# A 3x3 convolution with aligned row pairs, full tables for the own pair and 64x64 blocks in the array's four corners for the neighbouring ones

## What was changed

An output pair is now rows 2k and 2k+1. Both take input rows 2k-2 and 2k-1, one whole input pair: these products (3 taps x 3 products) stay full 128x128 ones. Row 2k-3, the second row of the pair before (64 partitions), goes into output row 2k alone, and row 2k, the first of the pair after, into output row 2k+1 alone: each is a 64x64 product. For even output columns the two go to output partitions 0-63 and 64-127, for odd ones the two halves of the output are swapped, by a full table whose column blocks are shifted by 64, so that the four products of one tap use four different corners of the array. The buffers hold 10 pairs instead of 9, the last pair, which wraps round to the start, is prepared apart, and the separate row 0 goes. For half of the groups VectorE adds in one instruction of 128 partitions instead of two of 64, and ScalarE copies out with one instruction instead of two.

```diff
-            def conv_group(dst, u, kk0, count, j):
-                taps = [(tap, pr, w3, src) for tap in range(3) for pr in range(2)
-                        for w3, src in ((conv_hi, NH), (conv_lo, NH), (conv_hi, NL))]
-                for i, (tap, pr, w3, src) in enumerate(taps):
...
-                    t = pe.matmul(dst, w3[:, pr * 3 + tap, :], src[u][:, kk0 + pr:kk0 + pr + count, jj, p0:p0 + P],
-                                  start=i == 0, stop=i == len(taps) - 1)
+            CONV = [(tap, w, src) for tap in range(3) for w, src in ((0, NH), (1, NH), (0, NL))]
+            def taken(src, u, rows, k0, count, tap, j):
...
+                return src[u][rows, k0:k0 + count, jj, p0:p0 + P]
+            def same_pair(dst, u, k0, count, j, first, last):
+                for i, (tap, w, src) in enumerate(CONV):
+                    t = pe.matmul(dst, conv_both[w][0][:, tap, C * j:C * j + P], taken(src, u, slice(0, P), k0 + 1, count, tap, j),
+                                  start=first and i == 0, stop=last and i == 8, skip_group_check=True)
+                return t
+            def next_pairs(dsts, u, k0, count, first, last):
+                for i, (tap, w, src) in enumerate(CONV):
+                    for j in range(2):
+                        even, odd = (slice(0, C), slice(C, P)) if j == 0 else (slice(C, P), slice(0, C))
+                        pe.matmul(dsts[j][even], conv_both[w][1][C:P, tap, :], taken(src, u, slice(C, P), k0, count, tap, j),
+                                  start=first[j] and i == 0, stop=last[j] and i == 8, skip_group_check=True)
+                        t = pe.matmul(dsts[j][odd], conv_both[w][1][0:C, tap, :], taken(src, u, slice(0, C), k0 + 2, count, tap, j),
+                                      start=first[j] and i == 0, stop=last[j] and i == 8, skip_group_check=True)
+                        if i == 8 and last[j]:
+                            t.then_inc(s_cv, 1)
             def conv(b, n):
                 c, m = n // 4, n % 4
                 if m == 0:
-                    pe.wait_ge(s_cp, b * 17 + c + 1)
-                pe.wait_ge(s_rs, (b * 16 + c) * 4 + m + 1)
-                past(pe)
-                conv_group(bank(m), c % 2, 4 * (m // 2), 4, m % 2).then_inc(s_cv, 1)
+                    pe.wait_ge(s_cp, b * 16 + c + 1)
+                if m % 2 == 0:
+                    pe.wait_ge(s_rs, (b * 16 + c) * 4 + m + 2)
+                    past(pe)
+                    same_pair(bank(m), c % 2, 4 * (m // 2), 4, 0, True, False)
+                    next_pairs((bank(m), bank(m + 1)), c % 2, 4 * (m // 2), 4, (False, True), (True, False))
+                else:
+                    same_pair(bank(m), c % 2, 4 * (m // 2), 4, 1, False, True).then_inc(s_cv, 1)
...
-                    if b is not None and h == HALVES:
-                        first_row(b)
...
-                act.activation(ost[s % 2][:, :, 1, m % 2, :], src[:, :, 0, :], ACT.Copy)
-                act.activation(ost[s % 2][:, :, 0, m % 2, :], src[:, :, 1, :], ACT.Copy).then_inc(s_oc, 1)
+                act.activation(ost[s % 2][:, :, :, m % 2, :], src, ACT.Copy).then_inc(s_oc, 1)
...
+                act.activation(NH[1][:, 8, :, 2:130], X[:, 127 * PAIR:128 * PAIR].rearrange("p (j n) -> p j n", n=P),
+                               ACT.Copy, scale=rs).then_inc(s_w, 1)
...
-                dve.scalar_tensor_tensor(dst[0:C], src[0:C], bias2[0:C, :], X4[0:C, k0 + 2:k0 + 9:2, :], ALU.add, ALU.add)
-                dve.scalar_tensor_tensor(dst[C:P], src[C:P], bias2[C:P, :], X4[C:P, k0:k0 + 7:2, :],
-                                         ALU.add, ALU.add).then_inc(s_rs, 1)
+                near = X4[:, k0:k0 + 7:2, :]
+                if m % 2 == 0:
+                    dve.scalar_tensor_tensor(dst, src, bias2[:], near, ALU.add, ALU.add).then_inc(s_rs, 1)
+                else:
+                    dve.scalar_tensor_tensor(dst[0:C], src[C:P], bias2[0:C, :], near[0:C], ALU.add, ALU.add)
+                    dve.scalar_tensor_tensor(dst[C:P], src[0:C], bias2[C:P, :], near[C:P], ALU.add, ALU.add).then_inc(s_rs, 1)
...
-                    pool.tensor_copy(buf[u][:, 0, :, :], buf[1 - u][:, 8, :, :])
-                    t = pool.tensor_copy(buf[u][:, 1:9, 1, 0:1], buf[u][:, 1:9, 1, 129:130])
+                    pool.tensor_copy(buf[u][:, 0:2, :, :], buf[1 - u][:, 8:10, :, :])
+                    t = pool.tensor_copy(buf[u][:, 2:10, 1, 0:1], buf[u][:, 2:10, 1, 129:130])
```

More of the change, by code:

```diff
@@ L47, in sem @@
             return ctx.enter_context(nc.semaphore(name))
-        X = sb("X", [P, NPX + PAIR])
-        R1 = sb("R1", [P, 129 * C])
+        X = sb("X", [P, NPX])
+        R1 = sb("R1", [P, 8400])
         SCR = sb("SCR", [P, 7680])
@@ L156, in fused_layers @@
         OH = [[SCR[:, 2048 + 256 * i + P * t:2048 + 256 * i + P * (t + 1)] for t in range(2)] for i in range(3)]
[L158 to L164, removed]
+        NH = [R1h[:, 2600 * u:2600 * (u + 1)].rearrange("p (k j n) -> p k j n", j=2, n=130) for u in range(2)]
+        NL = [R1h[:, 5200 + 2600 * u:7800 + 2600 * u].rearrange("p (k j n) -> p k j n", j=2, n=130) for u in range(2)]
+        ost = [R1[:, 5200 + 1024 * u:6224 + 1024 * u].rearrange("p (k r j o) -> p k r j o", r=2, j=2, o=C) for u in range(2)]
+        res = [R1[:, 7248:7760], R1[:, 7760:8272], SCR[:, 6656:7168], SCR[:, 7168:7680]]
+        pair0 = R1[:, 8272:8400]
+        conv_both = [(t.rearrange("p k n -> p (k n)")[:, 0:576].rearrange("p (t n) -> p t n", n=192),
+                      t.rearrange("p k n -> p (k n)")[:, 576:768].rearrange("p (t n) -> p t n", n=C))
+                     for t in (conv_hi[:], conv_lo[:])]
         s_const = sem("constants_loaded")
@@ L253, in fused_layers @@
         s_out = [sem(f"output_stored{u}") for u in range(2)]
-        s_e = sem("row0_step")
-        s_eout = sem("row0_stored")
+        s_w = sem("wrapped_pair_ready")
         block = ctx.enter_context(nc.Block())
@@ L348, in store @@
                 past(sp)
-                nr = 7 if s == HALVES - 1 else 8
-                sp.dma_start(o_rows[b][:, 8 * s + 1:8 * s + 1 + nr, :],
-                             ost[s % 2].rearrange("p k r j o -> p (k r) (j o)")[:, 0:nr, :]).then_inc(s_out[s % 2], 16)
+                sp.dma_start(o_rows[b][:, 8 * s:8 * s + 8, :],
+                             ost[s % 2].rearrange("p k r j o -> p (k r) (j o)")).then_inc(s_out[s % 2], 16)
             def halves_of(a, b):
@@ L360, in halves_of @@
                         store(b, h - 1)
-                    if b is not None and h == HALVES:
-                        sp.wait_ge(s_e, b * 5 + 5)
-                        past(sp)
-                        sp.dma_start(o_rows[b][:, 0:1, :], edge_t.rearrange("p (r n) -> p r n", r=1)).then_inc(s_eout, 16)
                     if a is not None and 2 <= h + 1 < HALVES:
@@ L369, in halves_of @@
                 if b is not None:
-                    sp.wait_ge(s_eout, 16 * (b + 1))
-                    past(sp)
                     for u in range(2):
@@ L420, in place @@
                         sp.dma_start(LQ[u][q][0:C, :], XL[u][rows, :]).then_inc(s_hl[u], 16)
-                sp.wait_ge(s_pad, 2 * b + 1)
+                sp.wait_ge(s_pad, 3 * b + 1)
                 past(sp)
@@ L468, in analyse @@
                 t.then_inc(s_wa, 1)
-            def conv_group(dst, u, kk0, count, j):
-                taps = [(tap, pr, w3, src) for tap in range(3) for pr in range(2)
-                        for w3, src in ((conv_hi, NH), (conv_lo, NH), (conv_hi, NL))]
-                for i, (tap, pr, w3, src) in enumerate(taps):
-                    col = j - (tap + 1)
-                    jj = col % 2
-                    p0 = 2 + (col - jj) // 2
-                    t = pe.matmul(dst, w3[:, pr * 3 + tap, :], src[u][:, kk0 + pr:kk0 + pr + count, jj, p0:p0 + P],
-                                  start=i == 0, stop=i == len(taps) - 1)
-                return t
+            CONV = [(tap, w, src) for tap in range(3) for w, src in ((0, NH), (1, NH), (0, NL))]
+            def taken(src, u, rows, k0, count, tap, j):
+                col = j - (tap + 1)
+                jj = col % 2
+                p0 = 2 + (col - jj) // 2
+                return src[u][rows, k0:k0 + count, jj, p0:p0 + P]
[3 more added lines that the diff above has]
+                                  start=first and i == 0, stop=last and i == 8, skip_group_check=True)
+                return t
+            def next_pairs(dsts, u, k0, count, first, last):
[8 more added lines that the diff above has]
+                            t.then_inc(s_cv, 1)
             def conv(b, n):
@@ L497, in turn @@
                 t.then_inc(s_ct, 1)
[L499 to L510, removed]
             def halves_of(a, b):
@@ L800, in image @@
                 past(pe)
-                tables = [table[:, i, :] for i in range(6) for table in (conv_hi, conv_lo)]
-                for i, table in enumerate(tables):
```

(56 more changed lines are left out.)

## The computation

```python
def _L3_conv_ref(x, kernel, bias):
    B, H, W, C = x.shape
    O, I, kh, kw = kernel.shape
    p = (kh - 1) // 2
    Hp, Wp = (H + 2 * p, W + 2 * p)
    ...                                  # of = product of the rfft2 of x and of the kernel, over C
    out = jnp.fft.irfft2(of, s=(Hp, Wp))
    out = jnp.roll(out, shift=(2 * p, 2 * p), axis=(-2, -1))
    out = out[:, :, p:p + H, p:p + W]
    out = out + bias
    return jnp.transpose(out, (0, 2, 3, 1))

def _gn(v, G=32, eps=1e-5):
    ...                                  # mean and variance over height, width and 2 channels
    return ((g - m) / jnp.sqrt(s + eps)).reshape(v.shape)

x = x + _L0_conv_ref(_gn(x), ...)        # wavelet mixing, dense, gelu
x = x + _L1_conv_ref(_gn(x), ...)        # Fourier modes
x = x + _L2_conv_ref(_gn(x), ...)        # nearest codebook entry
x = x + _L3_conv_ref(_gn(x), L3_conv_kernel, L3_conv_bias)
```

## The kernel as it stood

| | |
|---|---|
| time, median of 3 runs | 9274.84 us (9273.88 to 9286.91) |
| time of the profiled execution | 9281.76 us |
| its span | 9280.0 us |
| mean granted TensorE clock | 0.943 of full speed |
| PE busy | 8423.2 us (91%) |
| DVE busy | 7251.2 us (78%) |
| ACT busy | 5499.2 us (59%) |
| POOL busy | 2935.9 us (32%) |
| share of PE in the chain that ended last | 81%, of it 22% in the convolution's products (L478) |

### Profiler output for the unedited kernel

One profiled execution on the slowest core, in us unless ns is written; L12 is line 12 of the kernel. 1 busy time (PEld: TensorE's weight loads), 2 busy tenths in 40 slices (PEclk: granted clock), 3 DMA queues, 4 the chain that ended last, 5 costly groups with the idle time before them and its releaser, 6 DMA issues.

```text
span 9280.0 us, 200386 instructions
## 1 busy us (share of the span) xinstructions
PE 8423.2 (91%) x57424; PEld 4661.7 (50%) x57424; DVE 7251.2 (78%) x15959; ACT 5499.2 (59%) x9896; POOL 2935.9 (32%) x2756
## 2 busy tenths in 40 slices
PE   3789997899988998899988999899998899988999
PEld 2544455444564445644555445564455544555444
DVE  4779877797678976799767996679976798777984
ACT  2658536585366843678436783368834587355862
POOL 2324223242232422334223332224322243332420
PEclk7889999899989999899998999989999899998999
DMA  6112351123511234122441224312243122521212
GB/s 171 57 49 62 76 132 45 51 62 84 135 36 49 62 94 126 38 46 62 101 112 38 54 58 114 96 38 61 57 121 87 38 61 55 129 80 42 62 46 62
DMA packets 1178260, 683.85 MB, mean 74 GB/s; under 512 B 779520, under 2 KB 1044960, under 8 KB 1167072
## 3 DMA queue, kind: packets, MB, share of 16 engines
q1 hardware_dynamic: 1177312, 672.29, 27.8%
HBM read 295.36 MB, written 175.37 MB: 51 GB/s over the span
## 4 chain that ended last, share of the span: by engine, by line
PE 81%; DVE 6%; issue 5%; ACT 4%; DMA 2%; SPq 1%; DVEq 1%; POOL 1%; ACTq 0%; POOLq 0%
PE PS L478 22%; PE PS L774 11%; PE PS L747 11%; PE PS L750 9%; PE PS L761 5%; PE PS L707 4%; PE PS L583 3%; PE PS L457 3%; PE PS L496 2%; PE PS L466 2%; PE PS L614 2%; PE PS L566 1%; PE PS L714 1%; PE PS L656 1%; ACT PS L926 1%
## 5 line engine op out<-in xcount | busy, mean ns | idle before, releaser
L1392 DVE TENSOR_SCALAR_CACHE_REDUCE SCR<-PS 128x512 f16<-128x512 f32 x4096 | 2625.8, 688 | 46.2 <-PE PS L750 39.9
L1004 ACT ACTIVATE SCR<-PS,negsharp 128x512 fp8e4<-128x512 f32 x4096 | 2474.1, 694 | 0.1
L478 PE MATMUL PS<-R,conv_hi 128*128 128x512 f16 x6336 | 1957.7, 378 | 42.8 <-POOL R L1474 42.0
L747 PE MATMUL PS<-code_low,R 128*128 128x512 f16 x4096 | 1576.2, 385 | 44.6 <-DMA R<-R 38.3
L750 PE MATMUL PS<-code_top,R 97*128 97x512 f16 x4096 | 1569.6, 383 | 0.0
L478 PE MATMUL PS<-R,conv_lo 128*128 128x512 f16 x3168 | 1194.4, 378 | 0.0
L865 ACT ACTIVATE R<-PS 128x256 f32<-128x256 f32 x512 | 196.1, 383 | 1600.0 <-PE PS L496 1487.5
L1070 DVE BATCH_NORM_STATS2 bnst<-X 128x6 f32<-128x512 f32 x1536 | 1001.3, 685 | 50.9 <-ACT X L833 42.9
L478 PEld LDWEIGHTS PS<-R,conv_hi 128*128 128x128 f16 x6336 | 605.6, 96 | 756.2 <-issue 58.0
L1534 POOL TENSOR_TENSOR R<-X,tiny 128x1024 f16<-128x1024 f32 x240 | 454.3, 1893 | 1633.3 <-DMA R<-R 1633.3
L1012 ACT ACTIVATE R<-PS 128x512 int32<-128x512 int32 x1024 | 611.5, 597 | 403.6 <-PE PS L761 402.9
(11 more groups left out here) (180 smaller groups left out, 14473.0 us busy)
## 6 DMA issues: line engine op xcount, KB each, us to landing
R<-R SPq DMA_DIRECT2D x1536, 128.0 KB, 2.3
SCR<-x SPq DMA_DIRECT2D x512, 256.0 KB, 3.1
out<-R SPq DMA_DIRECT2D x248, 512.0 KB, 3.2
R<-mode_halves SPq DMA_DIRECT2D x48, 1024.0 KB, 4.8
SCR<-x SPq DMA_DIRECT2D x512, 64.0 KB, 2.7
row_bands<-SCR SPq DMA_DIRECT2D x120, 256.0 KB, 2.4
R<-row_bands SPq DMA_DIRECT2D x48, 512.0 KB, 7.1
SCR<-x SPq DMA_DIRECT2D x512, 32.0 KB, 2.5
```

Source lines behind the costliest of these rows:

```text
L478: t = pe.matmul(dst, w3[:, pr * 3 + tap, :], src[u][:, kk0 + pr:kk0 + pr + count, jj, p0:p0 + P], start=i == 0, stop=i == len(taps) - 1)
L747: pe.matmul(dst, LQ[c % 2][q][:, pix], code_low[:], start=True, stop=False)
L1004: act.activation(OH[k % 3][t2].bitcast(F8), bank(2 * (k % 3) + t2), ACT.Exp, bias=negsharp[:, k % 3, t2:t2 + 1], scale=SHARP, saturate=Fal ...
L1392: dve.tensor_scalar(sharp[n % 16], bank(2 * (k % 3) + t2), -SHARP, FAR, ALU.mult, ALU.min, accum_out=negsharp[:, k % 3, t2:t2 + 1]).then_i ...
```

## On the chip

Faster: a run takes 4.6% less time than it did.

| | before | after |
|---|---|---|
| time, median of 4 runs | 9277.14 us | 8849.53 us (8842.59 to 8851.23) |
| ratio, 95% interval | | 0.9536 (0.9519 to 0.9553) |
| span of the profiled execution | 9280.0 us | 8848.2 us |
| mean granted TensorE clock | 0.943 | 0.937 |
| PE busy | 8423.2 us | 7989.2 us |

A forecast was written before the change was run, and what follows sets the result against it. The prediction took TensorE as the bound of the convolution stage. From 9275 us it took 435 us for 256 halves and 24 for the first row, added 10 for wrapped pair and edges and 35 for waits: about 8860 us, range 8780 to 9020.

The forecast's parts named there:

- the only limit of the stage: Convolution with the next image's analysis: TensorE busy for all of 100 us, VectorE 74, ScalarE 34; TensorE stays the bound.
- The two splits combine: Quarter products: column groups and row groups, each seen overlapping separately, overlap together, so four quarters take about 0.23 us.
- The strongest counter-case: Quarters with different rows writing the same PSUM bank don't run together: about 9300 us; slower by over 0.2% given 0.11.
- The saving per half: Convolution half: quarters take 2.1 us in place of 4.0 us, less 0.18 us for switches; net 1.7 us.
- The cost of a change of form: Switching between a column-split and a full product on TensorE: 0.09 us, twice a half, 0.18 us.
- The sum: Whole kernel: 9275 - 435 - 24 + 10 + 35 = about 8860 us.
- The removed row 0: Separate first row of each image: dropping it saves perhaps 3 us an image, 24 us.
- The start of each image, with the wrapped pair: Wrapped pair and wider edges: they give back about 10 us.
- the 35 us for new waits in VectorE's part and the loads: Waits that appear in VectorE's part and in the loads: put at 35 us of added time.

## Afterwards

### Why the prediction was right

The forecast was 8860 us (8780 to 9020); the kernel took 8849.5 us. The main cause: four 64x64 products in four different corners of the array start within 0.01 us of each other, and the next four follow 0.22 us later, the distance of two full 128x128 products. So in a half (the work on two output banks: 36 full products before, 18 full ones and 36 quarters after) the 36 quarters take nine steps where 18 full products took eighteen, in a stage where TensorE is busy for all of the time.

**Where the limit lies.** The prediction took TensorE as the only limit of the stage, before and after. It holds: TensorE is busy for 100 of 100 us before and 99.8 after. With VectorE's addition and ScalarE's copy each split in two again, VectorE rose from 78 to 87 us of 100 and the time stayed (8849.1 us). VectorE's relief, though it is part of the diff, contributed nothing.

**The two splits combine.** The trace of before showed two column groups at once and, elsewhere, four row groups at once, never both. That they would combine into four corners was an inference, and it held. With the odd columns' quarters put into the same two corners as the even ones', the kernel took 9324.5 us against 9270.5 us of before: a half of 10.82 us in place of 8.85 us. The whole gain hangs on the swap of the output halves, which puts odd columns into the other two corners; the aligned pairs alone bring none.

**The strongest counter-case was wrong.** It said that two quarters with different rows that write the same PSUM bank would not run together, for about 9300 us. The change's first two quarters of a step are just that, partitions 64-127 and 0-63 of the input into two halves of one bank, and they start within 0.01 us. The Trainium skill, "TensorEngine Tiling (Array Packing)", section "Gotcha 1: PSUM Pressure", states that "Different row tiles cannot access same PSUM bank simultaneously"; by that rule this pair would have been serial. The measurement differs from it here, where the two also lie in different column groups. Two row groups in the same bank and the same columns do not occur in the kernel, so nothing is shown for them.

**The saving per half.** Forecast: 1.9 us from the quarters, less 0.18 us for two changes between full and quarter products, 1.7 us. Measured: 10.55 - 8.85 = 1.70 us, and 8.81 - 7.11 = 1.70 us in the last image, where there is no analysis beside it. The cost of a change of form, read as 0.09 us from another stage, was confirmed apart: with four more changes a half the kernel took 8949.0 us, 99 us more, 0.39 us a half, where 92 us were expected; the half in the trace grew by 0.45 us. The Trainium skill, "TensorEngine Tiling (Array Packing)", section "Key Properties", says that a change of tiling mode drains TensorE; the traces agree in that starts lie 0.31 us apart in place of 0.22 us at each change.

**The sum.** Over 256 halves 435 us were forecast; from first to last product the stage lost 425.8 us. The removed row 0 was worth 27.6 us (24 forecast). The start of each image, with the wrapped pair, costs 8 us (10 forecast), of which 6 are a longer wait for GpSimd's copies (42.0 us before, 48.0 us after).

The one term that was mis-sized is the 35 us for new waits in VectorE's part and the loads. Waits of TensorE inside the stage came to 2.4 us over all images after the change, for ScalarE's copies of the next image's blocks, and to none before. What stood in their place:

- In the first half of each image 5.6 us of the saving are missing in all, since the low clock lasts longer. The first product of an image starts at half of the full clock (1.2 of 2.4 GHz) in both kernels. Before, full clock came 3.2 to 3.7 us later, and the first half took 9.9 to 10.1 us. After, it came 5.7 to 6.0 us later in six of eight images, and there the first half took 9.3 to 9.4 us; in the fifth image it came after 2.6 us, and the first half took 7.88 us. TensorE had stood idle for 6.0 us just before the first product instead of 5.2 us, but in the fifth image too, so this alone does not decide it, and the cause of the longer low clock stays open.
- Twelve scattered halves took 9.0 to 9.6 us in place of 8.85 us, 4.7 us in all; the short waits for ScalarE lie in these.
- Stages whose code did not change took 13.6 us more. They differ between profiles by up to 30 us (6617 to 6647 us outside the convolution's products in seven kernels with the same code there), so this is no effect of the change that could be shown. It goes with the granted clock: outside the convolution the clock stood at half for 1001 us in the shortest of the seven and for 1056 and 1074 us in the two longest. Why the clock differs stays open.

That the sum came within 11 us of the time is thus luck in part: the allowance of 35 us was for waits that hardly appeared, and losses of another kind, 24 us in all, took their place.

**What the experiments corrected.** The forecast said nothing of the order of the products. After the result it was expected that only products that stand side by side in the program overlap, so that the order would have to alternate between corners. It is only loosely so. With all even columns' products ahead of all odd ones', 9360 us were expected and 9109.9 us measured; with nine products in one corner, then nine in the next, 10200 to 10360 us expected and 9714.6 us measured. In both, a product for a free corner started while three earlier ones still waited for a busy corner. With blocks of three nothing was lost at all (8838.3 us, half 8.85 us).

### What to carry to other kernels

When a contraction and an output both split into halves of 64, count the corners in use, not the size of the products: two corners make a pair of quarters cost a full product, and only four give back half. If the natural layout uses two opposite corners, storing half of the outputs with their partition halves swapped (by a table shifted by 64 columns and an addition that swaps back) opens the other two. Keep quarters together in long runs, as each change to full products and back costs about 0.2 us, and interleave corners at least every three products: three in a row lost nothing here, nine in a row lost 1.13 us a half, and nothing in between was tried.

### What the runs showed of the hardware

- TensorE started products out of program order between corners. With nine in a row for each corner the next corner's first product started beside the sixth, thus ahead of three earlier ones that waited, and never sooner; the ninth product of the pair of corners that came first, known by its signal to VectorE, started 0.66 us after the first of the other pair. With blocks of three there was no delay. The same held whether one or two corners were being filled (5 steps alone in both). The Trainium skill, "TensorE: Matmul & The Clock Gate", section "The mechanism", has matmuls start and end strictly in program order. By that the blocks of three would have had 13 steps in place of 9, halves of about 9.7 us by estimate, and 8.85 us were measured. The measurement decides. How the three come about was not tried further.
- A change between full and quarter products has 0.31 us between starts in place of 0.22 us, and the first product in a corner is followed after 0.25 us and not 0.22 us. Together a change costs 0.11 us (0.45 us for four).
- Quarter, half and full products of 512 columns all have starts 0.22 us apart within their part of the array; a 64x64 product alone in the array is no faster than a 128x128 one (2331.36 to 2331.59 in the order by corner).
